# Context products of a decoder kernel by Strassen's seven products over pairs of key tiles

## The reference, cut to the part that is changed

Eight layers (four attentions over a shared context, four feed-forward blocks) act on `x` (8 x 112 x 512). The changed part is all that depends on `ctx` (8 x 375 x 512) alone, in the attentions of the second, third and fourth pair. All of it is float32.

## Time and profile before

| | |
|---|---|
| time, median of 3 (lowest to highest) | 2093.32 us (2074.71 to 2094.96) |
| profiled execution: time, span | 2074.72 us, 2072.9 us |
| mean granted TensorE clock | 0.988 |
| busy: PE, PEld, DVE, ACT, POOL | 1985.6, 1133.8, 1150.0, 826.5, 188.0 us |
| moved by DMA | 192.44 MB |

### The profile page before, as it was taken

One profiled execution on the slowest core, in us unless ns is written; L12 is line 12 of the kernel. 1 busy time (PEld: TensorE's weight loads), 2 busy tenths in 40 slices (PEclk: granted clock), 3 DMA queues, 4 the chain that ended last, 5 costly groups with the idle time before them and its releaser, 6 DMA issues.

```text
span 2072.9 us, 28060 instructions
## 1 busy us (share of the span) xinstructions
PE 1985.6 (96%) x10192; PEld 1133.8 (55%) x10216; DVE 1150.0 (55%) x2593; ACT 826.5 (40%) x1734; POOL 188.0 (9%) x464
## 2 busy tenths in 40 slices
PE   8999999999899898999999999999889989989999
PEld 3444444544666543555555556566544456657665
DVE  1325455249321384776666668678656568873321
ACT  1333133411211263555555456455532246653331
POOL 1011110100000031111111111111010000000000
PEclk9999999999999999999999999999989989999999
DMA  6364433532462241111111121130000332210000
GB/s 241 141 223 179 178 138 131 230 143 110 155 216 65 84 177 50 50 54 44 47 44 48 44 105 52 53 114 18 23 19 11 111 118 94 99 58 6 12 12 16
DMA packets 64794, 192.44 MB, mean 93 GB/s; under 512 B 11474, under 2 KB 29906, under 8 KB 58943
## 3 DMA queue, kind: packets, MB, share of 16 engines
q1 hardware_dynamic: 62931, 152.90, 21.7%
q0 software_dynamic: 1728, 37.75, 4.7%
HBM read 124.61 MB, written 49.50 MB: 84 GB/s over the span
## 4 chain that ended last, share of the span: by engine, by line
PE 85%; DVE 10%; ACT 2%; issue 2%; DMA 1%; SPq 1%; POOL 0%; DVEq 0%; ACTq 0%
PE psum L120 59%; PE psum L113 9%; PE psum L2818 5%; PE psum L1747 5%; PE psum L1703 5%; PE psum L2624 2%; PE psum L1192 1%; DVE R L1368 1%; DVE small L2697 1%; DVE R L1367 1%; DMA R<-in_wkv 1%; DVE WK L2703 0%; SPq L439 0%; DVE WK L1358 0%; PE psum L540 0%
## 5 line engine op out<-in xcount | busy, mean ns | idle before, releaser
L120 PE MATMUL psum<-R,WK 128*125 128x512 f32 (+10 forms) x2520 | 902.5, 506 | 23.0 <-DMA WK<-in_ctxT 7.5
L120 PEld LDWEIGHTS psum<-R,WK 128*125 128x125 f32 (+4 forms) x2534 | 412.7, 171 | 422.1 <-issue 341.9
L113 PE MATMUL psum<-small,WK 112*125 112x112 f32 (+5 forms) x2032 | 278.3, 267 | 36.2 <-DVE WK L1887 6.3
L113 PEld LDWEIGHTS psum<-small,WK 112*125 112x125 f32 (+5 forms) x2032 | 222.6, 154 | 140.1 <-issue 79.0
L120 PE MATMUL psum<-WK,R 128*32 128x128 f32 (+3 forms) x1752 | 201.2, 358 | 4.8 <-ACT WK L2655 1.9
L120 PEld LDWEIGHTS psum<-WK,R 128*32 128x32 f32 (+3 forms) x1752 | 109.4, 136 | 69.3 <-issue 23.8
L120 PE MATMUL psum<-R 128*128 128x224 f32 (+4 forms) x576 | 135.0, 380 | 12.6 <-DVE R L2087 11.2
L120 PE MATMUL psum<-X,WK 128*112 128x375 f32 (+1 forms) x512 | 126.5, 369 | 0.1
L1813 ACT ACTIVATE WK<-psum,small 112x487 f32<-112x487 f32 x128 | 97.0, 758 | 73.1 <-DVE small L1905 63.3
L120 PEld LDWEIGHTS psum<-X,WK 128*112 128x112 f32 x512 | 86.3, 176 | 72.5 <-issue 36.4
L120 PEld LDWEIGHTS psum<-R 128*128 128x128 f32 (+2 forms) x576 | 89.6, 169 | 57.8 <-issue 38.5
(11 more groups left out here) (246 smaller groups left out, 2246.8 us busy)
## 6 DMA issues: line engine op xcount, KB each, us to landing
R<-in_wf POOLq DMA_DIRECT2D x6, 4096.0 KB, 13.9
d_w<-R POOLq DMA_DIRECT2D x6, 2048.0 KB, 19.4
R<-d_w SPq DMA_DIRECT2D x6, 2048.0 KB, 9.5
WK<-in_ctxT SPq DMA_DIRECT2D x16, 750.0 KB, 6.3
d_v<-WK SPq DMA_DIRECT2D x16, 750.0 KB
R<-in_wq SPq DMA_DIRECT2D x7, 1024.0 KB, 9.8
R<-in_wo SPq DMA_DIRECT2D x6, 1024.0 KB, 17.4
d_k<-X SPq DMA_DIRECT2D x8, 750.0 KB, 5.1
```

The lines of the kernel that those rows point to most:

```text
L113: ins = pe.transpose(dst, src, idn[0:k, 0:k])
L120: ins = pe.matmul(dst, lhs, rhs, start=k == 0, stop=k == len(pairs) - 1)
```

```diff
             R = Area(R0)
-            wk1, wv1 = R.get(KT * D, kt=KT, e=D), R.get(KT * D, kt=KT, e=D)
-            wkv2, wkv3 = R.get(2 * KT * D, kt=KT, e=2 * D), R.get(2 * KT * D, kt=KT, e=2 * D)
+            w0, w1 = R.get(2 * KT * D, kt=KT, e=2 * D), R.get(2 * KT * D, kt=KT, e=2 * D)
+            turned = R.get(8 * D, m=4, kt=2, e=D)
...
             raw = R.get(WF)
             tern = R.get(WF, dt=BF16)
-            R = Area(R1, 8192)
-            fk = R.get(NS * D, rows=SP, n=NS, e=D)
...
             A = Area(WK)
-            ctxT = A.get(2 * KT * S, s=2, kt=KT, k=S)
-            kc, sq, kn, low, ex = (A.get(D, rows=SP) for _ in range(5))
-            k1o = A.get(NG * S, g=NG, k=S)
-            kv2o = A.get(KT * 132, c=KT, e=132)
-            bv3 = A.get(D, rows=SP)
-            v1o, v3o = (A.get(NS * D, rows=SP, n=NS, e=D) for _ in range(2))
-            k3o = Area(X, 5 * D).get(KT * S, c=KT, k=S)
-            ss, ssp, rk = tok[0:SP, 0:4], tok[0:SP, 4:8], tok[0:SP, 8:12]
...
+            vst = A.get(4 * D, rows=SP, s=2, j=2, e=D)
+            ss, ssp, rk = (tok[0:SP, at:at + 8].rearrange("p (j g) -> p j g", j=2) for at in (28, 36, 44))
             wsc, wr = tok[:, 12:20].rearrange("p (w r) -> p w r", w=2), tok[:, 20:28].rearrange("p (w r) -> p w r", w=2)
...
-                act_ring.wait_filled(eng, NB - 1, f"T_{NS - 1}")
-                dve_ring.wait_filled(eng, NB - 1, "kv_0")
+            NU = 3 * UNITS
...
+            finished = {(3 * b + 2) // 2 + UNITS: b for b in range(NB)}
+            quantized = {UNITS + 1 + 5 * w + r: (w, r) for w in range(2) for r in range(KT + 1)}
+
+            def tiles(n):
+                return [divmod(2 * (n % UNITS) + j, NS) for j in range(2)]
+
+            def plain(n):
+                return n % UNITS == 0
+
+            def kind(n):
+                return n // UNITS
+
+            def banks(n):
+                return bank[4 * (n % 2):4 * (n % 2) + 4]
+
+            def closing(n):
+
+                if n < 0:
+                    return []
+                if kind(n) == 1:
+                    return [(n, "kv")] * (n in finished) + [(n, "quant")] * (n in quantized)
+                return [(n, "T0"), (n, "T1")]
+
+            made_order, act_order, dve_order = [], [], []
+            for n in range(NU):
+                mid = closing(n - 1)
+                made_order += [(n, e) for e in (("k0", "v0") if plain(n) else ("m1", "k0", "m6", "m7", "m5"))] + mid
+                made_order += [(n, e) for e in (("k1", "v1") if plain(n) else ("k1", "v0"))]
+                act_order += [(n, "p1")] * (not plain(n)) + [(n - 1, "kn1")] * (n > 0 and kind(n - 1) == 0)
+                act_order += [(n, e) for e in (["sq0"], ["re0", "ex0"], [])[kind(n)]] + [(n, "p5")] * (not plain(n)) + mid
+                act_order += [(n, e) for e in (["kn0", "sq1"], ["re1", "ex1"], [])[kind(n)]]
+                late = "v1" if plain(n) else "v0"
+                dve_order += [(n, "k0"), (n, "v0" if plain(n) else "u2")]
+                dve_order += [(n, "ss0")] * (kind(n) == 0)
+                dve_order += [] if plain(n) else [(n, "u3")]
+                dve_order += [(n, "fk0")] * (kind(n) == 1)
+                dve_order += [] if plain(n) else [(n, "v1")]
+                dve_order += [(n, e) for e in (("k1", late, "ss1"), ("k1", late, "fk1"), ("k1", late))[kind(n)]]
...
+                for n in range(NU):
+                    if n and n + 2 < NU:
+                        made.wait(sp, n - 1, "v1" if plain(n - 1) else "k1")
+                        load(n + 2)
...
-                        (act_ring, f"T_{NS - 1}", "k1_stored", d_k1[:, b], k1o),
-                        (dve_ring, "kv_0", "kv2_stored", d_kv2[:, b], kv2o)):
-                    ring.wait_drained(sp, b, g)
-                    sp.dma_start(dst, src.rearrange("p a e -> p (a e)")).then_inc(sem(name), 16)
-
-            def quantized_step(pe, b, name, kind, j):
-                w = quantized[b]
-                act_ring.wait_free(pe, b, name)
-                if kind == "turn":
-                    pe.wait_ge(sem("context_identb"), 1)
-                    pe.wait_ge(sem("wi_whole"), w + 1)
...
             def pe(pe):
-                for b in range(NB):
...
+                                pe.wait_ge(sem("wscale_diagonal"), w + 1)
+                                for r in range(KT):
+                                    ins = product(pe, k[0:T, r * P:(r + 1) * P], [(ones[:, 0:T], dg[:, w, r])])
+                            ins.then_inc(made.sem, 1)
+                        return
+                    if kind(n) == 0:
+                        if n == 0:
+                            pe.wait_ge(sem("context_small"), 16 * 7)
+                        vector.wait(pe, n, "v1")
+                        scalar.wait(pe, n, "kn0")
+                    else:
+                        vector.wait(pe, n, "v1")
+                    src = two[0 if kind(n) == 0 else n % 2]
+                    transposes(pe, [(v[:, g * SP:(g + 1) * SP], src[:, g * P:(g + 1) * P]) for g in range(NG)], ident
+                               ).then_inc(made.sem, 1)
+                    if not plain(n):
+                        scalar.wait(pe, n, "p5")
+                    if kind(n) == 0:
+                        scalar.wait(pe, n, "kn1")
+                    else:
+                        vector.wait(pe, n, "k1")
+                    src = two[1] if kind(n) == 0 else c21
+                    transposes(pe, [(k[:, g * SP:(g + 1) * SP], src[:, g * P:(g + 1) * P]) for g in range(NG)], ident
+                               ).then_inc(made.sem, 1)
+
...
+                for n in range(NU):
+                    w = w1 if kind(n) == 1 else w0
+                    at = cT[:, n % 3]
+                    b0, b1, b2, b3 = (b[0:SP, :] for b in banks(n))
+                    loaded(pe, n)
+                    if plain(n):
+                        pe.wait_ge(sem(("context_w0", "context_w1", "context_wv")[kind(n)]), (16, 16, 32)[kind(n)])
+                        free(n, 0)
+                        product(pe, b0, [(at[:, kt, 0:SP], w[:, kt, 0:D]) for kt in range(KT)]).then_inc(made.sem, 1)
+                        if n == 0:
+                            pe.wait_ge(sem("context_wv"), 16)
+                        free(n, 1)
+                        product(pe, b1, [(at[:, kt, 0:SP], w[:, kt, D:2 * D]) for kt in range(KT)]).then_inc(made.sem, 1)
+                        close(n - 1)
+                        free(n, 2)
+                        product(pe, b2, [(at[:, kt, SP:], w[:, kt, 0:D]) for kt in range(KT)]).then_inc(made.sem, 1)
+                        free(n, 3)
+                        product(pe, b3, [(at[:, kt, SP:], w[:, kt, D:2 * D]) for kt in range(KT)]).then_inc(made.sem, 1)
+                        continue
+                    s1, s2, s3, s4 = (sums[:, n % 2, m] for m in range(4))
+                    t1, t2, t3, t4 = (turned[:, m] for m in range(4))
+                    free(n, 0)
+                    product(pe, b0, [(at[:, i, 0:SP], w[:, i, 0:D]) for i in range(2)]).then_inc(made.sem, 1)
+                    free(n, 1)
+                    product(pe, b1, [(at[:, 2 + i, 0:SP], w[:, 2 + i, 0:D]) for i in range(2)]).then_inc(made.sem, 1)
+                    pe.wait_ge(sem("context_sums"), n - kind(n))
+                    pe.wait_ge(sem("context_turned"), kind(n) + 1)
+                    free(n, 2)
+                    product(pe, b2, [(s2[:, i], t2[:, i]) for i in range(2)]).then_inc(made.sem, 1)
+                    free(n, 3)
+                    product(pe, b3, [(s3[:, i], t3[:, i]) for i in range(2)]).then_inc(made.sem, 1)
+                    scalar.wait(pe, n, "p1")
+                    product(pe, b0, [(s1[:, i], t1[:, i]) for i in range(2)]).then_inc(made.sem, 1)
+                    close(n - 1)
+                    vector.wait(pe, n, "k0")
+                    product(pe, b1, [(at[:, 2 + i, SP:], t4[:, i]) for i in range(2)]).then_inc(made.sem, 1)
+                    vector.wait(pe, n, "u2")
+                    product(pe, b2, [(s4[:, i], w[:, 2 + i, D:2 * D]) for i in range(2)]).then_inc(made.sem, 1)
+                close(NU - 1)
...
+                def absolute(n, i):
+                    m, r = divmod(n, 5)
+                    if r in (1, 2) and m < 6:
+                        j = 2 * r - 2 + i
+                        if i == 0:
+                            act.wait_ge(sem(f"context_raw{r - 1}"), 16 * (m + 1))
+                        if m and j == 0:
+                            act.wait_ge(sem("context_ternary"), 5 * m)
+                        if j:
+                            act.wait_ge(sem("context_abs"), 4 * m + j)
+                        act.activation(below, raw[:, j * 2048:(j + 1) * 2048], ACT.Abs,
+                                       accum_out=wsum[:, m, j:j + 1]).then_inc(sem("context_abs"), 1)
+                    if n == 4 and i == 0:
                         act.wait_ge(sem("weights_raw"), 16 * 3)
```

(281 more changed lines are left out.)

556 lines of the change are left out of this document (311 added, 245 removed).

## The result

The changed kernel took 2164.96 us (median of 4; 2160.81 to 2166.92) against 2086.68 us (4 runs) of the kernel before: a ratio of 1.0377, 95% interval 1.0315 to 1.044. It is slower. The kernel before comes out at two levels: beside the experiments 12 of its 19 runs (median 2078.95 us) took 2074.86 to 2079.14 us and 7 took 2093.02 to 2096.89 us, and the changed kernel lies more than 60 us above both. The profiled executions span 2162.7 and 2072.9 us.

The account below looks back on a forecast made before the run. The prediction took TensorE's stream in the context stage as the bound: 44 us saved less 27 us of stalls gives 17, with a shorter first load about 20 us; forecast 2073 us, range 2046 to 2100.

Parts of the forecast that it names:

- TensorE's products and transposes would take 44 us less if it never waited: Context stage: products fall from 490 to 436 us, 96 more key transposes add 10 us, saving 44 us without waits.
- The stalls behind the thresholds: Six units where VectorE waits for a threshold before the next first key: about 27 us with spline terms and weights' absolute values.
- the time of GpSimd from a sum to its threshold, taken as 9.2 us: From the all-reduce to the threshold GpSimd needs 9.2 us, while VectorE sits in that wait.
- GpSimd's sums of the context: GpSimd's sums in the context stage were said to have room; no cost was counted.
- The transfers: Transfers were said to have room; no cost counted, and a shorter first load was to gain a little.
- The spline coefficients moved into the attention: At the attention's start, a seam where TensorE waited for a late VectorE, gain and loss were taken as equal.
- TensorE's clock: In the context stage, the first 530 us, TensorE was taken as busy without a gap at full clock; no slowdown was priced.
- a serial chain of additions over three engines: Rival: additions make every unit, not six, wait about 2 us, ending near 2120 us; chance given for slower overall 0.14.

## Why the prediction was wrong

The prediction forecast 2073 us, a gain of 20; the kernel took 2164.96 us, 78 us more than the 2086.68 us measured beside it. **The cause is the all-reduce over partitions on GpSimd, which the new order of the work puts on TensorE's path.** With the seven all-reduces left out of the changed kernel (each partition's own sum scaled instead), it took 2075.13 us, 90 us less; left out of the kernel before, they moved nothing (2077.99 us against 2078.95, ratio 1.0009, interval 0.997 to 1.0047). The old order had VectorE go on with drains while a threshold was made (0.6 us of idle time before its 24 first compares); the new one has VectorE wait for it between two units (76.0 us in six waits), with the next unit's first key behind the wait.

Point by point:

- **TensorE's products and transposes would take 44 us less if it never waited: 36 us of it are measured.** From the start to the first attention TensorE was out of waits for 519.6 us before (529.3 less 9.7) and for 483.7 us in the changed kernel without all-reduces (522.5 less 38.8). That is 36 us; in that run the granted clock was below 1.00 in four stretches of 50 us of the first 500 (0.97, 0.97, 0.99, 0.91), which stands for up to 8 us more, an estimate from these shares.
- **The stalls behind the thresholds: the mechanism right, the size wrong, and this term turned the sign.** The prediction said that VectorE sits in the wait for six thresholds and so holds back the next unit's first key, on which TensorE waits. It priced this at 27 us in all: 9 us in each of the two units of the first pass over the context, which has the norms, 5 in the one of the third pass, and little in the three of the second, where other products fill in. Measured were 14.5 and 16.8, then 13.9, then 3.7, 7.6 and 7.0: 63.5 us. With this term alone put right, the forecast gain of 17 us is a loss of 20. (The two other waits for the first key make 4.6 us.)
- **Why that term was too small: the time of GpSimd from a sum to its threshold, taken as 9.2 us.** That figure was read from the start of the all-reduce's record, at a place where GpSimd had already waited 8.77 us for VectorE. Right behind its own arithmetic GpSimd shows 6.1 to 7.6 us without any instruction ahead of the record. In unit 2, 18.4 us passed from the end of VectorE's sum (50.7 us) to its first compare (69.1 us), and TensorE waited 14.53 us. The trace of the kernel before held the warning: its one all-reduce behind GpSimd's own arithmetic took 18.6 us (174.78 to 193.36) up to the next instruction, 10.91 of them ahead of the record.
- **GpSimd's sums of the context were put at nothing ("have room"): wrong.** The seventh all-reduce, for the single extra matrix, has no threshold that VectorE waits for at once, but it kept GpSimd from the next sums of the context, and TensorE waited 13.8 us. With VectorE's wait moved one unit on, the kernel took 2135.82 us (one run): the waits for the key fell from 68.1 to 13.5 us, those for the sums rose from 13.8 to 38.7. So moving the wait one unit on does not mend it.
- **The transfers were put at nothing too: wrong in part.** Two waits of 11.0 and 8.9 us for line 742, ScalarE's copy of the transposed keys, go back to the stores of the keys of earlier units (ScalarE waited 12.4 us for the first of them, shortly after the loads of `x` had taken 13.2 us of the issuing queue among the stores). In the kernel without all-reduces they are still there, 8.6 us each.
- **The spline coefficients moved into the attention, forecast as neither gain nor loss: about 8 us lost there.** Without all-reduces the attention's first transposes began 6.8 us earlier than in the kernel before, but the projections of its second pair of batches began 1.5 us later (575.3 and 573.8 us). In between stands one wait of 4.6 us for the copy behind the coefficients' split, and matmuls at the lower clock.
- **TensorE's clock: left out.** The same stream took 498.8 us out of waits in the changed kernel (613.7 less 114.9) and 483.7 without all-reduces: 15 us that the waits cost beyond their own length. The 28 matmul passes of one unit took 13.95 us after a wait of 14.53 us; in the run without all-reduces they took 12.28 us after a wait of 0.54 us, and 13.98 after one of 2.93. The granted clock was 0.83 in 150 to 200 us of the changed kernel, a mean over stretches at its two levels of 1.2 and 2.4 GHz, and 1.00 there without all-reduces. The Trainium skill, TensorE: Matmul & The Clock Gate, section HAM oscillation, describes matmuls that begin at the lower clock after TensorE has stood waiting; this trace agrees.
- **The rival that the prediction named for a slower kernel, a serial chain of additions over three engines that holds every unit by 2 us and ends near 2120 us: the right side for the wrong reason.** With all additions kept and the all-reduces gone, the waits for the first key were 8.9 us in all. Putting GpSimd's addition on VectorE, with the all-reduces kept, saved 21 us (2143.72 us in one run), so the addition costs something beside them, but the stalls behind the thresholds remained (57.7 us for the first key).

The sum closes on the rows. Without all-reduces the attention starts 91.2 us earlier than in the changed kernel (522.5 for 613.7): 76.1 us of waits and 15.1 us of slower stream. Of the 44 us nothing is left there: the two store waits (17.2), the key (8.9), 3.2 us without a releaser, the slower clock (up to 8) and the attention's start (8) take 45. That kernel is level with the one before: 2075.13 us against 2078.95, ratio 0.9958, interval 0.9928 to 0.9988, and the profiled executions span 2074.6 and 2072.9 us. A version that keeps exact thresholds and takes the all-reduce off GpSimd was not tried, nor was one that only takes the gap ahead of the all-reduce's record off the path.

## What to carry to other kernels

When work moves onto an engine that also serves rare long operations, price the long ones by the time from the handing over to the result in the new neighbourhood, and ask who waits behind them in program order. An operation that was free while its engine idled and its consumer had other work is not free when both are in the main chain. Read that time from a place where the engine comes from other work, not from one where it had been waiting: here the two are some 15 us and 9 us. A saving of 44 us on TensorE needs every one of its suppliers on time; waits of 115 us and 15 us of slower stream ate it more than twice.

## What the runs showed of the hardware

- An all-reduce of one column over 128 partitions kept GpSimd for 14.3 us (54.05 to 68.31) right behind other GpSimd work, and for 13.6 to 15.9 us at the four like it; the one for the extra matrix took 18.7 us (100.27 to 118.98). Where GpSimd had waited 9.4 us for its input, 9.6 us passed from the start of the record (240.43 to 249.99). The record itself shows only 0.4 to 1.3 us. The Trainium skill, GPSIMD Engine Reference, section 4.1 Engine selection, sends a reduction along partitions to GpSimd. In this case seven of them cost 90 us in the new order and nothing measurable in the old one.
- GpSimd's float32 addition of 125 x 512 took 1.69 us in the mean (line 1183) where VectorE's took 0.72 (line 995, both inputs in SBUF). The same section calls GpSimd about two times slower for two inputs; the trace has 2.35.
- VectorE's compare of 1920 columns with one input rose from a mean of 1.22 to 1.73 us beside GpSimd's additions, and was 1.31 us with one of them taken away. Single rows show two levels and more: at 91.72 us, 0.56 us into GpSimd's addition of 125 x 512, it took 2.22 us; at 103.46 us, with no addition running, 1.22. At 76.59 us it began 0.08 us before such an addition and took 1.21 us, and the addition took 2.26 instead of 1.77. The rows at 180.32 and 193.90 us repeat the two cases, so in these rows whichever began first kept its length. The Trainium skill, GPSIMD Engine Reference, section 1 Specifications, says that the two engines share their SBUF interfaces, with contention for VectorE's instructions in a 2-port mode or with two SBUF inputs. The rows agree with shared interfaces; in which mode the compare ran, no run here shows.
